# Key sums in blocks of 32 output rows, value rows paired across an expert pipeline, and a head norm by halves of the channels with GpSimd's power

## The chip, the cores and the metric

The kernel runs on the 8 cores of one Trainium2 chip. Each core computes one of the 8 batch rows and needs nothing from the others. The metric is device microseconds of the slowest core.

## The reference

Two layers on x of shape (8, 512, 256); each adds an attention and a feed-forward part to x. The change touches layer zero alone: a recurrence with 16 heads of K = 16 keys and 16 values, run forwards and backwards over the 512 tokens, beside a feed-forward part with 8 experts, of which each token takes two.

```python
def fwd_step(S, inp):
    rt, kt, vt, wt = inp
    S = jnp.exp(wt)[..., None] * S + kt[..., None] * vt[..., None, :]
    return (S, jnp.einsum('bhk,bhkv->bhv', rt, S))
...
y = (y_f + y_b).transpose(1, 0, 2, 3).reshape(B, T, D)
y = y * jax.nn.sigmoid(dx @ gate_w + gate_b)
eps = 1e-05 * 8.0 ** 2
yg = y.reshape(B, T, H, K)
mu = yg.mean(-1, keepdims=True)
var = yg.var(-1, keepdims=True)
yn = ((yg - mu) / jnp.sqrt(var + eps)).reshape(B, T, D) * ln_w + ln_b
return yn * g @ Wo
```

## The kernel before

Channels lie on the 128 partitions (two halves c of 128 = 8 heads x 16 keys), tokens along the free axis. `layer_zero` first makes r, k, v, w, g and the gate by matmuls on split f16 halves (to about 66 us), then runs two things side by side in a loop over 30 steps s, written out per engine:

- **The experts.** 15 jobs j of 128 token rows, two steps each. TensorE's order in step s is `up(s)` (L1046), `turn_tokens` in even steps (L1081), `down(s//2-1, s%2)` (L1072), `turn_hidden(s-1)` (L1057). ScalarE makes the silu (L838) and copies out of PSUM (L845, L854, L860), VectorE multiplies in `product(s)` (L671). `turn_hidden(s-1)` waits for `product(s-1)`. Jobs 8 to 14 take weights by an index, and GpSimd gathers them (`gather_weights`, L475 and L479) into one of three buffers, which is free when job j-3 has used it.
- **The recurrence.** 16 groups n: half c = n // 8 and two value rows. For a group VectorE multiplies k by the replicated values (`outer`, L681), does two pairs of scans (L692 forwards, L694 backwards), adds both ways (`sum_ways`, L699) and multiplies by r (`weigh`, L705). That is three pieces: a pair, a pair, and sum, outer of the next group and weigh. VectorE runs piece 2s, `product(s)`, piece 2s+1 in step s, so 48 pieces fill 24 steps (`Y_FROM` = 24). TensorE then sums over the keys of each head in `sum_keys(n)` (L1092), two matmuls of 128x512 with a 128-column window of a 0/1 matrix, added up over 8 groups in PSUM bank 7.
- **Behind the recurrence.** `gate_y(c)` (L711) gates a half out of bank 7, in steps 13 and 25. With both halves there, TensorE turns y to token rows (`turn_y`, steps 25 and 26), ScalarE copies it (L940), VectorE centres all 16 heads (L719, L723, step 26) and sums squares (L728, L730, step 27), ScalarE takes the root (L944, with a table load before and after it), VectorE the reciprocal and the product (step 28), TensorE turns back (`turn_yn`, L1112, steps 29 and 30), ScalarE applies ln_w and ln_b (L948), VectorE g, and `mixer_out` (L1120) multiplies by Wo behind the last `down`.
- **Work for layer one.** In steps 22 to 25 (`FFN1_STEPS`) its first weights pass through the buffer of the replicated values: a load of 768 KB on SP's queue (`load_ffn1`, L377), ScalarE's f16 copy (L936) and GpSimd's difference (L510), in GpSimd's order between the gathers of weights. Then SP loads `down1` and the constants (`load_consts1`).

At the end GpSimd waits for all stores of y and issues eight gathers (L489); VectorE adds them to x with the residual, and layer one begins. Each queue (SP's DMA issues too) keeps its written order. Memory of layer one's `consts1` holds r, k, w and v until the last weigh.

## Time and profile before

| | us |
|---|---|
| three runs shown: median, lowest, highest | 427.29, 417.44, 428.83 |
| the profiled execution | 417.73 |
| its span on the slowest core (core 3) | 416.0 |
| the spans of the eight cores | 407.6 to 416.0 |
| busy: TensorE | 355.1 (85%) |
| busy: VectorE | 278.6 (67%) |
| busy: ScalarE | 154.6 (37%) |
| busy: GpSimd | 80.2 (19%) |

The profile is one execution, taken on the slowest core, and times in it count from the span's start. An engine's row says how long it worked, not that it was needed then: what a change is worth is read from the stretch in which it lies. The stretches here are the projections (0 to 66 us), scans with experts (66 to about 208), the rest of the experts with the head norm (to 249), the gathers of the outputs (to 266), and layer one (to 416). Matmuls are pipelined, and their ends are modelled.

### The profile page before, as it was taken

The numbers are of one execution on the slowest core, as the hardware profiler recorded it, in microseconds if no ns is written. First come the engines' busy times: TensorE is split into PE (matmuls) and PEld (weight loads), VectorE is DVE, ScalarE is ACT, GpSimd is POOL, SyncE is SP. The second block draws the span as 40 slices with busy tenths as digits, with TensorE's granted clock in tenths as the row PEclk, the third lists the DMA queues.
The fourth block names the chain that finished last, engine by engine and source line by source line (L and its number), as shares of the span: only waits on it lengthen the run. The fifth ranks groups of instructions, "written<-read, shape, count | busy, mean of one in ns | idle before, by whom it ended". The sixth has DMA issues, their size and how long they took to land. (4 is left out here: it accounts for less than half of the span.)

```text
span 416.0 us, 5443 instructions; the slowest of 8 cores (407.6 to 416.0 us)
## 1 busy us (share of the span) xinstructions
PE 355.1 (85%) x1928; PEld 216.3 (52%) x1928; DVE 278.6 (67%) x439; ACT 154.6 (37%) x302; POOL 80.2 (19%) x80
## 2 busy tenths in 40 slices
PE   0885688989999999999869793299999999998996
PEld 0521235655666656666446472145534445867675
DVE  3879755999999999999912433649895334166012
ACT  1352363222212222122423430074386554366751
POOL 3375520000001222122474006330000000030000
PEclk9995699999999999999997897578999999999999
DMA  6995778899998899993499912100000000000001
GB/s 167 249 296 205 176 140 238 234 294 212 275 298 247 250 240 254 337 261 148 154 269 314 321 54 77 36 0 2 0 2 2 2 2 0 2 0 2 2 2 52
DMA packets 22107, 60.48 MB, mean 145 GB/s; under 512 B 6256, under 2 KB 12944, under 8 KB 20032
## 3 DMA queue, kind: packets, MB, share of 16 engines
q1 hardware_dynamic: 18864, 42.09, 36.9%
q0 software_dynamic: 2784, 17.70, 13.9%
q8 instruction: 16, 0.26, 0.3%
q10 hardware_dynamic: 432, 0.34, 0.3%
q14 instruction: 11, 0.09, 0.1%
HBM read 54.08 MB, written 6.03 MB: 144 GB/s over the span
## 5 line engine op out<-in xcount | busy, mean ns | idle before, releaser
L1046 PE MATMUL b_bank<-b_up_w,b_xgT 128*128 128x384 f32 (+2 forms) x300 | 83.2, 426 | 7.2 <-DMA b_up_w<-in_ffn_up,b_weight_row 6.6
L1046 PEld LDWEIGHTS b_bank<-b_up_w,b_xgT 128*128 128x128 f32 x300 | 55.2, 196 | 35.4 <-issue 11.5
L1072 PE MATMUL b_bank<-b_down_w,b_work 128*128 128x256 f32 x180 | 47.9, 394 | 0.3
L838 ACT ACTIVATE b_work<-b_bank 128x384 f32<-128x384 f32 (+1 forms) x30 | 13.9, 463 | 80.6 <-PE b_bank L1046 80.6
L1627 ACT ACTIVATE b_prob<-b_bank 128x384 f32<-128x384 f32 (+1 forms) x72 | 35.4, 542 | 14.5 <-PE b_bank L1809 14.3
L692 DVE TENSOR_TENSOR_SCAN b_fwd<-consts,b_kv 128x512 f32<-128x512 f32 x32 | 38.8, 1213 | 0.0
L694 DVE TENSOR_TENSOR_SCAN b_bwd<-b_kv,consts 128x511 f32<-128x511 f32 x32 | 38.3, 1196 | 0.0
L1072 PEld LDWEIGHTS b_bank<-b_down_w,b_work 128*128 128x128 f32 x180 | 31.2, 192 | 9.4 <-issue 6.3
L1092 PE MATMUL b_bank<-b_fwd,b_key_sum 128*128 128x512 f32 x64 | 30.9, 606 | 6.0 <-DVE b_fwd L705 6.0
L1706 PE MATMUL b_bank<-b_xh,ffn 128*128 128x512 f16 x96 | 31.5, 392 | 0.0
L671 DVE TENSOR_TENSOR b_work<-b_work,b_bank 128x384 f32<-128x384 f32 (+1 forms) x30 | 15.2, 506 | 24.0 <-ACT b_work L838 23.9
L1805 PE MATMUL b_bank<-b_qT,b_kz 96*128 96x192 f16 (+4 forms) x128 | 27.3, 273 | 2.2 <-ACT b_prob L1627 2.0
L964 PE MATMUL b_bank<-b_work 128*128 128x512 f16 x66 | 21.0, 487 | 5.2 <-issue 3.5
L1809 PE MATMUL b_bank<-consts 128*128 128x128 bf16 (+1 forms) x128 | 23.9, 230 | 0.0
L1759 PE MATMUL b_bank<-ffn,b_hid 128*128 128x256 f32 x96 | 22.7, 382 | 0.0
L699 DVE TENSOR_TENSOR b_fwd<-b_fwd,b_bwd 128x1024 f32<-128x1024 f32 x16 | 21.8, 1365 | 0.3
L845 ACT ACTIVATE b_work<-b_bank 128x384 f32<-128x384 f32 x30 | 14.7, 491 | 19.6 <-PE b_bank L1057 18.3
L681 DVE TENSOR_TENSOR b_kv<-consts,b_v_rep 128x1024 f32<-128x1024 f32 x16 | 19.5, 1219 | 3.5 <-ACT b_g L883 3.5
L475 POOL DMA_INDIRECT b_up_w<-in_ffn_up,b_weight_row x7 | 8.6, 1234 | 68.4 <-PE b_bank L1046 67.0
L479 POOL DMA_INDIRECT b_down_w<-in_ffn_down,b_weight_row x7 | 12.4, 1777 | 44.5 <-PE b_bank L1072 43.9
L1805 PEld LDWEIGHTS b_bank<-b_qT,b_kz 96*128 96x128 f16 x128 | 12.3, 97 | 16.4 <-ACT b_prob L1627 11.1
L1821 PE MATMUL b_bank<-b_prob,b_v 128*32 128x64 f32 (+5 forms) x352 | 20.1, 325 | 0.4 <-ACT b_prob L1627 0.2
(254 smaller groups left out, 560.9 us busy)
## 6 DMA issues: line engine op xcount, KB each, us to landing
b_up_w<-in_ffn_up SPq DMA_DIRECT2D x8, 1408.0 KB, 8.9
b_v_rep<-scratch_v SPq DMA_DIRECT2D x128, 64.0 KB
b_down_w<-in_ffn_down SPq DMA_DIRECT2D x8, 768.0 KB, 11.3
b_v_rep<-in_ffn_up SPq DMA_DIRECT2D x4, 768.0 KB, 6.7
scratch_xg<-b_zeros SPq DMA_DIRECT2D x1, 1920.0 KB, 14.5
b_xg<-scratch_xg SPq DMA_DIRECT2D x15, 128.0 KB
scratch_yg<-b_work SPq DMA_DIRECT2D x15, 128.0 KB
ffn<-in_ffn_down SPq DMA_DIRECT2D x1, 1536.0 KB, 19.1
```

The costliest lines, as they stand in the source:

```text
L692: dve.tensor_tensor_scan(fwd[:, n % 2, j, :], w[:, c, :], kv[:, n % 2, j, :], 0.0, ALU.mult, ALU.add).then_inc(scanned, 1)
L694: dve.tensor_tensor_scan(bwd[:, j, T - 2::-1], kv[:, n % 2, j, T - 1:0:-1], w[:, c, T - 1:0:-1], 0.0, ALU.add, ALU.mult).then_inc(scanned, 1)
L699: dve.tensor_tensor(fwd[:, n % 2], fwd[:, n % 2], bwd[:], ALU.add).then_inc(summed, 1)
L964: ins = pe.matmul(ps, ww, vv, start=first and n == 0, stop=last and n == 2)
L1046: ins = pe.matmul(ps[:, to:to + size], xgT[:, j % 2, c], up_w[:, j % NW, c, first:first + size], start=c == 0, stop=c == C2 - 1)
L1072: ins = pe.matmul(bank[6][:, 0:D], hidT[0:size, j % 2, m], down_w[0:size, j % NW, m], start=m == 0, stop=m == HT0 - 1)
L1092: ins = pe.matmul(bank[7][:], key_sum[:, K - 1 - value:K - 1 - value + P], fwd[:, n % 2, j], start=value == 0, stop=value == K - 1)
L1627: act.activation(prob[i % 2][:, heads[0]:heads[0] + len(heads), 0:width], src, ACT.Exp, scale=0.25).then_inc(s["exp_out"], 1)
L1706: ins = pe.matmul(ps, w, v, start=first and n == 0, stop=last and n == 2)
L1759: ins = pe.matmul(bank[4 + t // 2][:, t % 2 * D:t % 2 * D + D], hid[:, m, cols], down1[:, m], start=n == 0, stop=n == MT1 - 1)
L1805: pe.matmul(ps, kz[0:R6, h, i * P:(i + 1) * P], qT[0:R6, 2 * j + h // 2, start:start + width], start=True, stop=False)
L1809: ins = pe.matmul(ps[:, 0:masked], identb, mask[:, 0:masked], start=False, stop=True)
```

## The change

**Key sums.** The 0/1 matrix becomes 56 columns wide, and `sum_keys` writes blocks of 32 rows of bank 7. A block holds 4 value rows x 8 heads. A group's two value rows were 2q and 2q+1; now they are q and q+8, whose blocks differ by two strips. So y's rows lie by value and head; the columns of gate_w and Wv are put in fitting order when they are split into f16 halves (strided reads), the gate's bias is loaded in that order by a small DMA of its own (`gate_b`), and ScalarE's copy after `turn_y` puts the heads back in order.

**Head norm by halves.** `HALF_MADE = [13, 25]`: after `gate_y(c)` TensorE turns that half in the same step, VectorE centres it and makes its variance one step later and normalises it two steps later. The factors are var to the power -0.5 on GpSimd (`head_factors`, a tensor_tensor of 128x32), half 0 ahead of the gather for job 10, half 1 behind the last gather. ScalarE's root and its table loads, and VectorE's reciprocal, go. `TURN_BACK = [26, 27]`; `mixer_out` moves from behind the last step into step 30.

**FFN1.** `FFN1_STEPS` becomes 24 to 27, and the difference moves from GpSimd to VectorE, behind `product(s)`. `down1` is loaded in step 15.

**Zero fill.** The expert rows in DRAM are zeroed from VectorE's `bwd` by pieces of 4 KB and 3 KB instead of from a tile of zeros by 1 KB; the first scan waits for these loads.

```diff
-        FFN1_STEPS = [Y_FROM + n for n in (-2, -1, 0, 1)]
+        FFN1_STEPS = [Y_FROM + n for n in (0, 1, 2, 3)]
+        HALF_MADE = [13, Y_FROM + 1]
+        TURN_BACK = [Y_FROM + 2, Y_FROM + 3]
+        NH = TT * HC
...
-        key_sum = sb("key_sum", [P, P + K - 1])
+        KEPT = 3 * HC
+        key_sum = sb("key_sum", [P, KEPT + HC + KEPT])
...
+        y_tok = [xnT[:, c].rearrange("p (n d) -> p n d", d=K) for c in range(C2)]
+        y_sq = tw[:].rearrange("p (n d) -> p n d", d=K)
...
+        split_to["gate"] = tuple(x.rearrange("p c (o v h) -> p (c o) v h", **by_value) for x in weight_halves["gate"])
+        weights["gate"] = weights["gate"].rearrange("p c (o h v) -> p (c o) v h", **by_value)
+        split_to["v"] = tuple(x.rearrange("p c (m q j) -> p (c m) q j", **by_pair) for x in weight_halves["v"])
+        weights["v"] = weights["v"].rearrange("p c (m j q) -> p (c m) q j", **by_pair)
...
-                sp.dma_start(keep["down1"], a["ffn1_down"]).then_inc(consts1_in, 16)
...
+                if s == 15:
+                    sp.dma_start(keep["down1"], a["ffn1_down"]).then_inc(consts1_in, 16)
...
-            for s in range(STEPS + 2):
-                j, odd = divmod(s + 3, 2)
-                if odd == 0 and E0 <= j < NJ:
-                    gather_weights(j)
-                if s in FFN1_STEPS:
-                    i = FFN1_STEPS.index(s)
-                    pool.wait_ge(ffn1_h_made, i + 1)
-                    pool.tensor_tensor(FFN1[i][2], stage1[:, i % 2], FFN1[i][1], ALU.subtract).then_inc(ffn1_l_made, 1)
+            def head_factors(c):
+                pool.wait_ge(var_made, 2 + c)
+                pool.tensor_tensor(gn[:, 2, c * NH:(c + 1) * NH], gn[:, 1, c * NH:(c + 1) * NH], gn[:, 3, 0:NH], ALU.pow)\
+                    .then_inc(rstd_made, 1)
+
+            for j in range(E0, NJ):
+                if 2 * j - 5 > HALF_MADE[0] and 2 * j - 7 <= HALF_MADE[0]:
+                    head_factors(0)
+                gather_weights(j)
+            head_factors(1)
             gather_outputs()
...
+                for c in range(C2):
+                    if s == HALF_MADE[c] + 1:
+                        center_heads(c)
+                        variance_heads(c)
+                    if s == HALF_MADE[c] + 2:
+                        norm_heads(c)
+                if s in FFN1_STEPS:
+                    i = FFN1_STEPS.index(s)
+                    dve.wait_ge(ffn1_h_made, i + 1)
+                    dve.tensor_tensor(FFN1[i][2], stage1[:, i % 2], FFN1[i][1], ALU.subtract).then_inc(ffn1_l_made, 1)
+                for c in range(C2):
+                    if s == TURN_BACK[c] + 1:
+                        gate_heads(c)
...
                 for j in range(VQ):
-                    value = q * VQ + j
-                    ins = pe.matmul(bank[7][:], key_sum[:, K - 1 - value:K - 1 - value + P], fwd[:, n % 2, j],
-                                    start=value == 0, stop=value == K - 1)
+                    rows, at = divmod(q + j * (K // VQ), 4)
+                    ins = pe.matmul(bank[7][32 * rows:32 * rows + 32], key_sum[:, KEPT - HC * at:KEPT - HC * at + 32],
+                                    fwd[:, n % 2, j], start=at == 0, stop=at == 3)
...
+            def turn_y(c):
+                pe.wait_ge(y_made, c + 1)
                 for t in range(TT):
...
+            def turn_back(c):
+                pe.wait_ge(yn_made, c + 1)
+                pe.wait_ge(yt_out, C2 + c)
...
             def mixer_out():
                 pe.wait_ge(y_gated_made, C2)
-                pe.wait_ge(prod_made, STEPS)
+                pe.wait_ge(prod_made, STEPS - 1)
...
+                if s in HALF_MADE:
+                    turn_y(HALF_MADE.index(s))
+                if s in TURN_BACK:
+                    turn_back(TURN_BACK.index(s))
+                if s == STEPS:
+                    mixer_out()
```

On GpSimd, before, from the gather for job 12 to the gathers of the outputs (L475 and L479 are a job's two weight gathers, L510 FFN1's difference):

```order
L475 DMA b_up_w<-in_ffn_up,b_weight_row 128x2816
L479 DMA b_down_w<-in_ffn_down,b_weight_row 128x1536
L510 TENSOR_TENSOR ffn<-b_v_rep,ffn 128x1536
L475 DMA b_up_w<-in_ffn_up,b_weight_row 128x2816
L479 DMA b_down_w<-in_ffn_down,b_weight_row 128x1536
L510 TENSOR_TENSOR ffn<-b_v_rep,ffn 128x1536 x2
L475 DMA b_up_w<-in_ffn_up,b_weight_row 128x2816
L479 DMA b_down_w<-in_ffn_down,b_weight_row 128x1536
L510 TENSOR_TENSOR ffn<-b_v_rep,ffn 128x1536
L489 DMA b_fwd<-scratch_yg,b_slot_id 128x256 x8
```

The four differences have left GpSimd's queue. The same place in the changed kernel (L489 and L493 are the weight gathers, L519 the power, L503 the gathers of the outputs):

```order
L489 DMA b_up_w<-in_ffn_up,b_weight_row 128x2816
L493 DMA b_down_w<-in_ffn_down,b_weight_row 128x1536
L489 DMA b_up_w<-in_ffn_up,b_weight_row 128x2816
L493 DMA b_down_w<-in_ffn_down,b_weight_row 128x1536
L519 TENSOR_TENSOR b_gn<-b_gn 128x32
L503 DMA b_fwd<-scratch_yg,b_slot_id 128x256 x8
```

Nothing stands between the gathers of jobs 13 and 14 now, and the second power is the last thing before the outputs.

On VectorE, in the changed kernel, steps 14 and 15, from the last operation of weigh(9) to the sum of group 10 (L736 to L749 centre half 0 and make its variance, L753 normalises it, L686 is the product, L709 and L711 the scans, L716 the sum):

```order
L722 TENSOR_TENSOR b_fwd<-b_fwd,consts 128x1024
L736 TENSOR_REDUCE b_gn<-b_xnT 128x32
L738 TENSOR_SCALAR b_gn<-b_gn 128x32
L740 TENSOR_TENSOR b_xnT<-b_xnT,b_gn 128x512
L745 TENSOR_TENSOR b_tw<-b_xnT 128x512
L747 TENSOR_REDUCE b_gn<-b_tw 128x32
L749 TENSOR_SCALAR b_gn<-b_gn 128x32
L709 SCALAR_TENSOR_TENSOR b_fwd<-consts,b_kv 128x512
L711 SCALAR_TENSOR_TENSOR b_bwd<-b_kv,consts 128x511
L686 TENSOR_TENSOR b_work<-b_work,b_bank 128x320
```

Before, the scans stood right behind the weigh in this place; the six rows between are new, and the norm stands one pair of scans later.

On TensorE, the end of layer zero before (L1112 is the turn back, L1057 `turn_hidden`, L1072 `down`, L1120 `mixer_out`):

```order
L1112 MATMUL b_bank<-ident,b_kv 128x128 x4
L1072 MATMUL b_bank<-b_down_w,b_work 128x256 x3
L1057 MATMUL b_bank<-ident,b_work 128x128 x2
L1057 MATMUL b_bank<-ident,b_work 64x128
L1112 MATMUL b_bank<-ident,b_kv 128x128 x4
L1072 MATMUL b_bank<-b_down_w,b_work 128x256 x3
L1120 MATMUL b_bank<-b_rwkv_wo,b_kv 128x256 x8
```

The changed kernel there (L1080 `turn_hidden`, L1095 `down`, L1137 `mixer_out`):

```order
L1080 MATMUL b_bank<-ident,b_work 128x128 x3
L1095 MATMUL b_bank<-b_down_w,b_work 128x256 x3
L1080 MATMUL b_bank<-ident,b_work 128x128 x2
L1080 MATMUL b_bank<-ident,b_work 64x128
L1137 MATMUL b_bank<-b_rwkv_wo,b_y 128x256 x8
L1095 MATMUL b_bank<-b_down_w,b_work 128x256 x3
```

The turns back have gone to steps 26 and 27, and `mixer_out` stands ahead of the last `down`.

## Rows read from the trace of the kernel before

**Rows 1.** Spans and mean granted TensorE clock of two cores

```profile
core 2: 407.6 us, clock 0.954
core 3: 416.0 us, clock 0.938
```

**Rows 2.** Busy time by stretch, core 3, the scans

```profile
core 3: us, PE busy (x) PEld busy (x) DVE busy (x) ACT busy (x) POOL busy (x), PEclk, DMA share, GB/s
100.00:140.00 40.00, 39.19 (x158) 25.56 (x157) 39.93 (x41) 8.68 (x20) 1.14 (x1) 1.00 0.94 283
```

**Rows 3.** Timeline of VectorE, core 3: start, us, instruction, idle before

```profile
87.94 1.22 DVE L692 TENSOR_TENSOR_SCAN b_fwd<-consts,b_kv 128x512 f32<-128x512 f32 x1
...
90.30 1.22 DVE L699 TENSOR_TENSOR b_fwd<-b_fwd,b_bwd 128x1024 f32<-128x1024 f32 x1
...
93.72 0.55 DVE L671 TENSOR_TENSOR b_work<-b_work,b_bank 128x384 f32<-128x384 f32 x1
```

**Rows 4.** Timeline of TensorE, core 3, key sums (x counts weight loads too)

```profile
199.62 1.88 PE L1092 MATMUL b_bank<-b_fwd,b_key_sum 128*128 128x512 f32 x4
201.34 2.74 PE L1046 MATMUL b_bank<-b_up_w,b_xgT 128*128 128x384 f32 x8
...
208.43 1.98 PE L1092 MATMUL b_bank<-b_fwd,b_key_sum 128*128 128x512 f32 x4 [1.93 <-DVE b_fwd L705]
```

**Rows 5.** Timelines of GpSimd and of VectorE, core 3, steps 22 and 23

```profile
202.93 3.10 POOL L510 TENSOR_TENSOR ffn<-b_v_rep,ffn 128x1536 f16<-128x1536 f32 x1 [12.08 <-ACT ffn L936]
206.19 1.77 POOL L475 DMA_INDIRECT b_up_w<-in_ffn_up,b_weight_row  x1 [0.15 <-issue]
...
203.21 0.49 DVE L671 TENSOR_TENSOR b_work<-b_work,b_bank 128x320 f32<-128x320 f32 x1 [0.90 <-ACT b_work L838]
203.61 3.50 DVE L699 TENSOR_TENSOR b_fwd<-b_fwd,b_bwd 128x1024 f32<-128x1024 f32 x1
```

**Rows 6.** Timeline of TensorE, core 3, steps 26 to the end

```profile
218.88 5.49 PE L1046 MATMUL b_bank<-b_up_w,b_xgT 128*128 128x384 f32 x8 [3.68 <-DMA b_up_w<-in_ffn_up,b_weight_row]
...
239.79 2.50 PE L1046 MATMUL b_bank<-b_up_w,b_xgT 128*128 128x320 f32 x12
...
247.36 1.76 PE L1072 MATMUL b_bank<-b_down_w,b_work 128*128 128x256 f32 x6
249.04 3.72 PE L1120 MATMUL b_bank<-b_rwkv_wo,b_kv 128*128 128x256 f32 x16
```

**Rows 7.** Timelines of GpSimd and VectorE, core 3: first output gather, powers

```profile
252.01 0.97 POOL L489 DMA_INDIRECT b_fwd<-scratch_yg,b_slot_id  x1 [23.57 <-DMA scratch_yg<-b_work]
...
263.20 0.89 POOL L514 TENSOR_TENSOR rstd<-var,minus_half 128x3 f32<-128x3 f32 x1 [1.54 <-DVE var L760]
266.89 0.55 POOL L1286 TENSOR_TENSOR rstd<-var,minus_half 128x1 f32<-128x1 f32 x1 [2.80 <-POOLq L122]
...
263.47 1.07 DVE L766 SCALAR_TENSOR_TENSOR x_tok<-b_fwd,b_w_sel,x_tok 128x256 f32<-128x256 f32 x2 [0.35 <-DMA b_fwd<-scratch_yg,b_slot_id]
```

**Rows 8.** Timeline of TensorE, core 3, layer one: a matmul to 32 partitions

```profile
306.64 1.06 PE L1821 MATMUL b_bank<-b_prob,b_v 128*32 128x512 f32 x8
307.64 0.34 PE L1805 MATMUL b_bank<-b_qT,b_kz 96*128 96x384 f16 x1
```

**Rows 9.** Timeline of VectorE, core 3: gate_y and a small operation

```profile
210.45 0.69 DVE L711 SCALAR_TENSOR_TENSOR b_y<-b_gate,b_bank 128x512 f32<-128x512 f32 x1 [1.61 <-PE b_bank L1092]
...
228.44 0.20 DVE L721 TENSOR_SCALAR b_gn<-b_gn 128x64 f32<-128x64 f32 x1
```

**Rows 10.** TensorE after an idle: timeline of core 5, stretch of core 3

```profile
220.24 0.81 PE L1102 MATMUL b_bank<-ident,b_y 128*128 128x128 f32 x4 [3.61 <-ACT b_kv L940]
220.84 4.04 PE L1046 MATMUL b_bank<-b_up_w,b_xgT 128*128 128x320 f32 x12
...
220.00:222.00 2.00, 2.00 (x4) 1.03 (x4) 0.00 (x0) 0.00 (x0) 0.00 (x0) 0.50 1.04 312
```

**Rows 11.** Tile b_v_rep: loads of FFN1 by issue to landing; timeline of ScalarE's copy

```profile
DMA to landing us min/median/max: 5.1/6.7/11.4
...
223.77 1.48 ACT L936 ACTIVATE ffn<-b_v_rep 128x1536 f16<-128x1536 f32 x1 [8.06 <-DMA b_v_rep<-in_ffn_up]
```

More of the change, by code:

```diff
@@ L448, in low_weight @@
                 pool.wait_ge(weight_h_made, SPLIT.index(what) + 1)
-                high, low = weight_halves[what]
+                high, low = split_to[what]
                 pool.tensor_tensor(low, weights[what], high, ALU.subtract).then_inc(weight_l_made, 1)
@@ L690, in scan @@
                     dve.wait_ge(summed, n)
+                else:
+                    dve.wait_ge(xg_zeroed, 16 * 2)
                 for j in some:
@@ L722, in center_heads, with variance_heads, norm_heads, gate_heads @@
                 own.settle()
-                own.add(dve.tensor_tensor(y_tok, y_tok, total.rearrange(each, o=1).broadcast_to([P, TT * H, K]), ALU.subtract))
+                own.add(dve.tensor_tensor(y_tok[c], y_tok[c], total.rearrange(each, o=1).broadcast_to([P, NH, K]), ALU.subtract))
                 own.settle()
-            def sum_squares():
+            def variance_heads(c):
+                squares = gn[:, 1, c * NH:(c + 1) * NH]
+                own.add(dve.tensor_tensor(y_sq, y_tok[c], y_tok[c], ALU.mult))
                 own.settle()
-                own.add(dve.tensor_tensor(y_sq, y_tok, y_tok, ALU.mult))
+                own.add(dve.reduce_sum(squares, y_sq, AX))
                 own.settle()
-                dve.reduce_sum(gn[:, 2], y_sq, AX).then_inc(var_made, 1)
-            def norm_heads():
-                dve.wait_ge(yt_out, 3)
-                own.add(dve.reciprocal(grstd, gn[:, 3]))
-                own.settle()
-                dve.tensor_tensor(y_tok, y_tok, grstd.rearrange(each, o=1).broadcast_to([P, TT * H, K]), ALU.mult)\
-                   .then_inc(yn_made, 1)
-            def gate_heads():
-                for c in range(C2):
-                    dve.wait_ge(yt_out, c + 4)
-                    dve.tensor_tensor(y_gated[:, c], y_gated[:, c], g[:, c], ALU.mult).then_inc(y_gated_made, 1)
+                dve.tensor_scalar(squares, squares, 1.0 / K, 1e-5 * 8.0 ** 2, ALU.mult, ALU.add).then_inc(var_made, 1)
+            def norm_heads(c):
+                dve.wait_ge(rstd_made, 2 + c)
+                dve.tensor_tensor(y_tok[c], y_tok[c], gn[:, 2, c * NH:(c + 1) * NH].rearrange(each, o=1)
+                                  .broadcast_to([P, NH, K]), ALU.mult).then_inc(yn_made, 1)
+            def gate_heads(c):
+                dve.wait_ge(yt_out, C2 + c + 1)
+                dve.tensor_tensor(y[:, c], y[:, c], g[:, c], ALU.mult).then_inc(y_gated_made, 1)
             def residual():
@@ L778, in piece @@
                     weigh(n)
+            dve.wait_ge(mixer_in, 16 * 6)
+            dve.tensor_scalar(gate_b[:], gate_b[:], 0.5, None, ALU.mult).then_inc(vec_ready, 1)
             rank_scores()
@@ L788, in _ @@
             dve.wait_ge(late_in, 16 * 4)
-            dve.tensor_copy(key_sum[:], key_sum_in[:]).then_inc(key_sum_made, 1)
+            own.add(dve.memset(key_sum[:], 0.0))
+            own.settle()
+            dve.tensor_copy(key_sum[:, KEPT:KEPT + HC].rearrange("p (h o) -> p h o", o=1),
+                            key_sum_in[:, K - 1:K - 1 + P].rearrange("p (h v) -> p h v", v=K)[:, :, 0:1]).then_inc(key_sum_made, 1)
             dve.wait_ge(unit_out, unit_end["g"])
@@ L825, in high_weight @@
                 act.wait_ge(weight_in[what], 16)
-                act.activation(weight_halves[what][0], weights[what], ACT.Copy).then_inc(weight_h_made, 1)
+                act.activation(split_to[what][0], weights[what], ACT.Copy).then_inc(weight_h_made, 1)
             def high_mixed(i):
@@ L872, in unit @@
                 if what == "gate":
-                    ins = act.activation(gate[:, c], ps, ACT.Tanh, bias=vecs[:, 9, c:c + 1], scale=0.5)
+                    ins = act.activation(gate[:, c], ps, ACT.Tanh, bias=gate_b[:, c:c + 1], scale=0.5)
                 elif what == "tw":
```

103 lines of the change are left out of this document (39 added, 64 removed).

## The prediction

> **What bounds the kernel now.** I read the cores first [rows 1]: the program's time is that of its slowest core, core 3, with 416.0 us, while core 2 needs 407.6 at nearly the same clock. The profiled execution took 417.73 us, so 1.7 us lie around the span. The three runs shown have a median of 427.29 and a lowest of 417.44; my sum is made against 417.73, and the median stands 2.3% above it.
>
> Then the busy time of the engines by stretch [rows 2]. From 66 to 203 us layer zero runs its scans beside the experts: in the 40 us from 100 on, VectorE is busy 39.93 and TensorE 39.19. Both look full, but the ends of matmuls are modelled, so I looked at VectorE's order in time [rows 3]: a pair of scans takes 2.36 us from start to start, the three wide operations after it (sum, outer, weigh) 3.42, and nothing is idle between. TensorE does wait, 1.93 us before the last key sum and in smaller pieces before others [rows 4]. VectorE bounds this stage, TensorE is close behind.
>
> Third, the end of the stage [rows 5]. GpSimd waits 12.08 us for the first FFN1 half (L510) and only then issues the weights of job 13, at 206.19. While L510 runs (202.93 to 206.03), VectorE's sum (L699) takes 3.50 instead of its usual 1.22 us, and the product before it came 0.90 late. TensorE then stands 3.68 us for those weights, and the eight instructions behind that wait take 5.49 instead of 2.74 us [rows 4, 6]. The last `down` ends at 249.12 (247.36 + 1.76), `mixer_out` (L1120, 3.72 us) runs behind it, and GpSimd's eight gathers of the outputs begin at 252.01 [rows 7]. They pace VectorE up to layer one, which the change leaves alone. So the number to follow is the end of the last `down`.
>
> **The change part by part.** *Key sums in blocks of 32.* Today a group's two matmuls of 128x512 hold TensorE 1.72 us from start to start (199.62 to 201.34) [rows 4]. After it the two write different strips of 32 partitions. The nearest rows are layer one's attend (L1821), four matmuls of the same 512 columns and type, each to 32 partitions: 1.00 us from its start to that of the next work [rows 8], so they go side by side. I take 0.92 for two; 16 x 0.8 = 12.8 us of TensorE. On the path this is 0, because VectorE covers it: the wait of 1.9 us becomes 2.7. If the two did not go side by side, TensorE would be where it was, some 1.8 us later at the end of the stage.
>
> *Half the head norm inside the scans.* VectorE gets, in steps 14 and 15, five operations on 128x512 and two on 32 columns. A 128x512 operation takes 0.69 and a small one 0.20 [rows 9], so 5 x 0.69 + 2 x 0.2 = 3.9 us, all on the bound engine. Nothing hides it.
>
> *TensorE's turn of y in step 13.* It now waits for `gate_y(0)`, which VectorE does after a pair of scans and a triple. From `product(12)` on that is 0.5 + 2.3 + 3.4 + 0.7 = 6.9 us; TensorE has about 3 of work left: an idle of 3.7 to 4.2 us in a place where the kernel before has none. Other idles tell the price: 3.61 us on core 5 is followed by an odd `up` of 4.04 instead of 2.50 us [rows 6, 10], 3.68 us on core 3 by an even one of 5.49 instead of 2.74 [rows 4, 6], and the granted clock of that stretch is 0.50, the lower level [rows 10]. VectorE needs `up(14)` about 5 us after `gate_y(0)`; at the high level it is there after 3.5, at the low one after 6.5. I take 0.7 us lost, between 0 and 1.9.
>
> *Power on GpSimd.* The factors of a half are one power of 128x32. Before has powers of one and of three columns, 0.55 and 0.89 us [rows 7]: 0.17 per column on 0.38, so 32 columns give 0.38 + 32 x 0.16 = 5.5 us. The lower bound is the power of one column, 0.55, if further columns cost next to nothing (L510 does 1536 plain ones in 3.10 [rows 5]); I take 5.5, since the rows of the same operation rise by the column. For half 0 GpSimd is free only when `down(6,1)` has ended and its gather is issued, so `norm_heads(0)` comes 1.2 us late (0 to 3).
>
> *FFN1's low halves on VectorE, two steps later.* GpSimd is no longer held, so 2.3 us of the port's stall and the 0.9 of the late product go [rows 5], and job 13's weights are issued some 10 us earlier against their need; the idle of 3.68 goes with them. What is late next is the load of FFN1 itself.
>
> The stage: 3.9 + 0.7 + 1.2 - 2.3 - 0.9 = +2.6. The last weigh ends at 211.0 instead of 208.4.
>
> *The tail.* The first FFN1 load is issued after `store_y(10)`, about 5.5 us before that, and lands a median 6.7 after its issue [rows 11]: 212.2. ScalarE's copy 1.5, VectorE's subtraction of 1536 columns 1.75 (from 1.22 for 1024 and 0.69 for 512 [rows 3, 9]), `gate_y(1)` 0.7, `product(25)` 0.5: 216.6. The second load may take the 11.4 of the row, landing at 217.3; copy, subtraction and product end at 221.0. Six operations of centring and variance 3.3: 224.3. Power 5.5, norm 0.7: 230.5. TensorE has by then waited nearly 5 us. Turn back 0.45; then `up(28)` and its step 4.3 and the rest as in [rows 6] from 239.79 to 249.12 without the two turns, 8.4: 243.7. `mixer_out` now stands ahead of the last `down`, not behind it: 3.4, so 247.1. The idle of nearly 5 us puts `up(28)` and the turn at the low level, +3.0, of which 2.75 as behind core 3's 3.68 us [rows 4, 6] and the rest for the turn: 250.1 against 249.1. The rest is as before: the gathers begin behind the last `down` in both.
>
> The sum: 417.73 + 1.0 = 418.7, I say 418.6. Everything else I cost at nothing: the strided splits of gate and v (both engines do them ahead of matmuls that wait for other operands), one small load, the zero fill from another tile, and `down1` in step 15, whose cover is that all loads are issued two to three steps ahead.
>
> **The rivals.** *GpSimd's power holds VectorE (slower).* L699 shows that a GpSimd operation holds back a VectorE one with two inputs in SBUF for its whole length [rows 5]. The place is step 15, where the second pair of scans would wait out the power, 4.9 us instead of 1.2 (+3.7), and step 27, where FFN1's third subtraction (1.75) and a product (0.4) fall behind it (+2.1). It decides from about 2 us of power upward and gives 418.6 + 5.8 = 424.4. Against it: at 263.47 VectorE starts a two-input operation 0.27 us into a power of 0.89 and is not held [rows 7]. The power may read its inputs at once and compute afterwards; 32 columns need not behave so.
>
> The Trainium skill, "SBUF — State Buffer", section "Who interferes with whom", says that a VectorE instruction with two SBUF inputs and a GpSimd one that reads SBUF exclude each other, and whoever is second waits for the whole instruction. By that rule the time would be the rival's; L699 agrees with it, the row at 263.47 does not.
>
> *The power is cheap.* If it cost 1 us or less: -1.2 in the stage, -3.3 in the tail (the third subtraction then stands in front), and no long idle, -3.0: 411.1. For it speaks only that three points make a short line.
>
> *TensorE was the bound.* Then the 12.8 us come through and the time is near 406. Against it: VectorE's 39.93 of 40.
>
> *Transfers.* `down1` is 1.5 MB more in a stage that already moves 283 GB/s [rows 2]; if VectorE had to wait for all of it, 5.4 us: 424.
>
> *The pair is serial* (the change does not do what it says): +1.8, 420.4.
>
> **How the numbers follow.** Forecast 0.44, power holds VectorE 0.24, cheap power 0.14, transfers 0.06, serial pair 0.06, TensorE the bound 0.06. A measurement of this kernel tells about 2% from no change. Faster by more than that (under 409.4) are the TensorE case and a good quarter of cheap power with some of the forecast's edge: 0.12. Slower (over 426.1) are a third of the hold, and tails of transfers and of the forecast: 0.15. The rest, 0.73, is within 2%. The forecast's own range is 414 (no clock loss) to 422. The whole one goes from 409.5, cheap power, to 431: the hold with a low clock ends at 426, and the same kernel's runs reach 428.8, on which scale my 418.6 is 428.
>
> **What would show it.** Right: the key sum's next work 0.9 us after it; VectorE still without idle from 66 to 200; two powers of 5 to 6 us; an idle of TensorE near 4 us in step 13 and near 5 before the second turn back, each with matmuls at the low level; no wait for job 13's weights; the last `down` near 250. Wrong: a scan of 5 us beside the power (hold), a power under 2 us, VectorE waiting for `v_rep`, or the last `down` before 245 or after 254.

## The result, and the profile after

The changed kernel takes 426.14 us in its profiled execution, against 417.73 before. Over repeated runs the ratio to before is 1.0269, with a 95% interval of 1.0196 to 1.0341. Made again beside later experiments, with `down1` moved (which turned out to cost nothing there), it was 1.0292 (1.0260 to 1.0325). It is slower by 2 to 3%, where I forecast no change that can be measured. In some executions the cores of a die are granted a lower clock whatever the kernel; such runs, and in the means below such cores (mean granted clock under 0.90), are left out throughout.

The cores after, the slowest and one of the two fastest:

```profile
core 4: 424.4 us, clock 0.919
core 5: 416.9 us, clock 0.934
```

Before, seven of eight cores stood between 407.6 and 411.1 and one at 416.0 [rows 1]. After, all are at 416.9 or more, so this is no accident of one core. I cut the span of every core at three marks that both traces have: the first scan, the end of the last weigh, and the end of the last `down`. "Scans" is the stretch between the first two marks, "tail" the one between the last two. The means over the eight cores:

| us | to first scan | scans | tail | rest | span |
|---|---|---|---|---|---|
| before | 65.6 | 141.4 | 37.8 | 165.8 | 410.5 |
| after | 66.1 | 144.4 | 43.9 | 166.7 | 421.1 |

The loss, 10.5 us before rounding, is 0.5 + 3.0 + 6.1 + 0.9, so more than half of it lies in the tail. On the slowest cores it is 2.3 + 2.6 + 3.3 + 0.2 = 8.4: core 3 of before had its own stall of 3.68 us [rows 6] and the longest tail of its eight (40.7), which makes the tail's share look small.

**TensorE, core 4 after.** Timeline rows: start, us, instruction, and in brackets its idle time before and who ended it.

```profile
148.25 1.12 PE L1122 MATMUL b_bank<-ident,b_y 128*128 128x128 f32 x4 [3.47 <-DVE b_y L728]
149.16 3.71 PE L1069 MATMUL b_bank<-b_up_w,b_xgT 128*128 128x384 f32 x8
...
207.07 1.05 PE L1115 MATMUL b_bank<-b_fwd,b_key_sum 128*32 128x512 f32 x4
208.06 2.85 PE L1069 MATMUL b_bank<-b_up_w,b_xgT 128*128 128x384 f32 x8
...
220.91 0.66 PE L1122 MATMUL b_bank<-ident,b_y 128*128 128x128 f32 x4 [2.05 <-DVE b_y L728]
...
238.18 1.11 PE L1129 MATMUL b_bank<-ident,b_xnT 128*128 128x128 f32 x4 [7.61 <-DVE b_xnT L753]
239.08 4.81 PE L1069 MATMUL b_bank<-b_up_w,b_xgT 128*128 128x384 f32 x8
...
252.18 3.62 PE L1137 MATMUL b_bank<-b_rwkv_wo,b_y 128*128 128x256 f32 x16
255.64 1.65 PE L1095 MATMUL b_bank<-b_down_w,b_work 128*128 128x256 f32 x6
```

A key sum's pair now takes 0.99 us to the next work (207.07 to 208.06) where it took 1.72 [rows 4]. The wait for job 13's weights [rows 6] is gone. The turn of y in step 13 waits 3.47 us, and the second turn back waits 7.61, with the `up` behind it at 4.81 instead of 2.75 us, at a granted clock of 0.50 (238 to 240), the level of 1.2 GHz:

```profile
238.00:240.00 2.00, 1.82 (x6) 1.52 (x7) 2.00 (x3) 0.67 (x1) 0.00 (x0) 0.50 0.02 8
```

The last `down` ends at 257.3, not 249.1.

**What the 7.61 us wait for.** VectorE, core 4, behind the last weigh:

```profile
218.50 1.76 DVE L829 TENSOR_TENSOR ffn<-b_v_rep,ffn 128x1536 f16<-128x1536 f32 x1 [4.84 <-ACT ffn L961]
...
224.99 1.76 DVE L829 TENSOR_TENSOR ffn<-b_v_rep,ffn 128x1536 f16<-128x1536 f32 x1 [3.74 <-ACT ffn L961]
226.66 0.55 DVE L686 TENSOR_TENSOR b_work<-b_work,b_bank 128x384 f32<-128x384 f32 x1
227.13 0.68 DVE L736 TENSOR_REDUCE b_gn<-b_xnT 128x32 f32<-128x512 f32 x1
...
230.23 0.18 DVE L749 TENSOR_SCALAR b_gn<-b_gn 128x32 f32<-128x32 f32 x1
230.32 1.75 DVE L829 TENSOR_TENSOR ffn<-b_v_rep,ffn 128x1536 f16<-128x1536 f32 x1
...
237.43 0.69 DVE L753 TENSOR_TENSOR b_xnT<-b_xnT,b_gn 128x512 f32<-128x512 f32 x1 [4.96 <-POOL b_gn L519]
```

It stands still twice for a copy on ScalarE (4.84 and 3.74 us) and once for the power (4.96). ScalarE's copies wait for the loads:

```profile
216.98 1.48 ACT L961 ACTIVATE ffn<-b_v_rep 128x1536 f16<-128x1536 f32 x1 [3.71 <-DMA b_v_rep<-in_ffn_up]
...
223.47 1.48 ACT L961 ACTIVATE ffn<-b_v_rep 128x1536 f16<-128x1536 f32 x1 [3.75 <-DMA b_v_rep<-in_ffn_up]
```

SP issues the first two parts one behind the other, at 207.48 and 207.95 on this core and at 196.26 and 196.64 on core 3 before. Their times from issue to landing, core 4 after and then core 3 before (shortest, median, longest of the two):

```profile
DMA to landing us min/median/max: 9.5/12.5/15.5
```

```profile
DMA to landing us min/median/max: 5.1/5.8/6.6
```

The stretches in which these two were under way, in the same order (columns as in [rows 2]; the last two are the busy share of the DMA engines and GB/s):

```profile
208.00:224.00 16.00, 13.44 (x59) 8.54 (x58) 8.38 (x10) 4.25 (x8) 4.30 (x2) 1.00 0.91 287
```

```profile
196.00:203.00 7.00, 7.00 (x29) 4.40 (x28) 6.31 (x7) 1.63 (x2) 0.07 (x1) 1.00 0.63 226
```

Before, no gather of weights was under way beside the first two loads. Two steps later they fall beside two gathers, which GpSimd issued at 206.94 and 208.19 (its timeline). The 11.4 us in [rows 11] belong to the fourth load of before: SP issued it at 212.34, and it stood beside job 13's gathers already, with the DMA engines at 1.00 from 212 to 224.

**GpSimd, core 4 after**, the two powers:

```profile
161.00 6.01 POOL L519 TENSOR_TENSOR b_gn<-b_gn 128x32 f32<-128x32 f32 x1
...
230.50 6.90 POOL L519 TENSOR_TENSOR b_gn<-b_gn 128x32 f32<-128x32 f32 x1 [9.42 <-DVE b_gn L749]
```

And VectorE beside the first of them:

```profile
161.65 1.21 DVE L711 TENSOR_TENSOR_SCAN b_bwd<-b_kv,consts 128x511 f32<-128x511 f32 x1
...
164.29 1.19 DVE L711 TENSOR_TENSOR_SCAN b_bwd<-b_kv,consts 128x511 f32<-128x511 f32 x1
167.04 0.69 DVE L753 TENSOR_TENSOR b_xnT<-b_xnT,b_gn 128x512 f32<-128x512 f32 x1 [1.55 <-POOL b_gn L519]
```

The scans keep their length (1.19 to 1.21), and the norm waits 1.55 us for the power.

### The profile page after: what moved, and what is told of

It is laid out like the page before. It is cut to its first block and busy times, and to the rows that moved or that the text cites. A ratio compares the mean times of both kernels' runs of the same rounds, so it can differ in the third digit from the quotient of the medians.

```text
span 424.4 us, 5454 instructions; the slowest of 8 cores (416.9 to 424.4 us)
## 1 busy us (share of the span) xinstructions
PE 344.2 (81%) x1928; PEld 206.8 (49%) x1928; DVE 282.0 (66%) x451; ACT 152.5 (36%) x299; POOL 83.8 (20%) x78
## 5 line engine op out<-in xcount | busy, mean ns | idle before, releaser
L1069 PEld LDWEIGHTS b_bank<-b_up_w,b_xgT 128*128 128x128 f32 x300 | 54.1, 197 | 34.9 <-issue 18.0
L1095 PE MATMUL b_bank<-b_down_w,b_work 128*128 128x256 f32 x180 | 47.6, 392 | 0.6 <-ACT b_work L870 0.6
L1645 ACT ACTIVATE b_prob<-b_bank 128x384 f32<-128x384 f32 (+1 forms) x72 | 35.4, 541 | 14.5 <-PE b_bank L1827 14.3
L709 DVE TENSOR_TENSOR_SCAN b_fwd<-consts,b_kv 128x512 f32<-128x512 f32 x32 | 38.8, 1213 | 0.0
L711 DVE TENSOR_TENSOR_SCAN b_bwd<-b_kv,consts 128x511 f32<-128x511 f32 x32 | 38.3, 1197 | 0.0
L1095 PEld LDWEIGHTS b_bank<-b_down_w,b_work 128*128 128x128 f32 x180 | 30.8, 189 | 8.7 <-issue 5.0
L1115 PE MATMUL b_bank<-b_fwd,b_key_sum 128*32 128x512 f32 x64 | 17.7, 633 | 9.6 <-DVE b_fwd L722 9.6
L489 POOL DMA_INDIRECT b_up_w<-in_ffn_up,b_weight_row x7 | 11.3, 1610 | 68.0 <-PE b_bank L1069 66.3
L493 POOL DMA_INDIRECT b_down_w<-in_ffn_down,b_weight_row x7 | 13.1, 1872 | 58.1 <-PE b_bank L1095 58.1
L987 PE MATMUL b_bank<-b_work 128*128 128x512 f16 x66 | 19.2, 453 | 5.9 <-POOL b_work L473 5.1
L686 DVE TENSOR_TENSOR b_work<-b_work,b_bank 128x384 f32<-128x384 f32 (+1 forms) x30 | 15.2, 506 | 8.0 <-ACT b_work L863 8.0
L1823 PEld LDWEIGHTS b_bank<-b_qT,b_kz 96*128 96x128 f16 x128 | 12.3, 97 | 16.4 <-ACT b_prob L1645 11.1
L716 DVE TENSOR_TENSOR b_fwd<-b_fwd,b_bwd 128x1024 f32<-128x1024 f32 x16 | 19.5, 1222 | 0.2
```

The lines of the kernel that those rows point to most:

```text
L709: dve.tensor_tensor_scan(fwd[:, n % 2, j, :], w[:, c, :], kv[:, n % 2, j, :], 0.0, ALU.mult, ALU.add).then_inc(scanned, 1)
L711: dve.tensor_tensor_scan(bwd[:, j, T - 2::-1], kv[:, n % 2, j, T - 1:0:-1], w[:, c, T - 1:0:-1], 0.0, ALU.add, ALU.mult).then_inc(scanned, 1)
L716: dve.tensor_tensor(fwd[:, n % 2], fwd[:, n % 2], bwd[:], ALU.add).then_inc(summed, 1)
L1069: ins = pe.matmul(ps[:, to:to + size], xgT[:, j % 2, c], up_w[:, j % NW, c, first:first + size], start=c == 0, stop=c == C2 - 1)
L1095: ins = pe.matmul(bank[6][:, 0:D], hidT[0:size, j % 2, m], down_w[0:size, j % NW, m], start=m == 0, stop=m == HT0 - 1)
L1645: act.activation(prob[i % 2][:, heads[0]:heads[0] + len(heads), 0:width], src, ACT.Exp, scale=0.25).then_inc(s["exp_out"], 1)
```

## The experiments

Sixteen kernels ran, e9 being the changed one again. Their numbers first, so that each can be read against the others. "Scans", "tail" and "span" are means over the cores of the profiled execution as above. The ratio is to before on the same chip, with its 95% interval; where there is none, the lowest time stands beside the median of before in that call.

| kernel | scans | tail | span | ratio or lowest |
|---|---|---|---|---|
| before | 141.4 | 37.8 | 410.5 | |
| changed | 144.4 | 43.9 | 421.1 | 1.027 (1.020 to 1.034) |
| changed again (e9) | 144.3 | 43.6 | 421.3 | 428.2 / 416.9 |
| e13 `down1` late | 144.3 | 43.3 | 419.3 | 1.029 (1.026 to 1.033) |
| e1 loads early | 144.1 | 38.5 | 415.4 | 418.4 / 416.6 |
| e2 product for power | 142.6 | 39.0 | 413.5 | 1.003 (1.001 to 1.006) |
| e5 root on ScalarE | 142.7 | 40.5 | 415.5 | 421.7 / 416.8 |
| e4 `mixer_out` last | 144.2 | 40.1 | 415.9 | 424.4 / 416.6 |
| e8 wide key sums | 144.7 | 41.2 | 418.0 | 1.024 (1.019 to 1.028) |
| e3 before with blocks | 141.2 | 38.0 | 410.6 | 1.003 (0.998 to 1.007) |
| e6 = e5 + e1 + e4 | 142.7 | 37.3 | 412.4 | 1.003 (0.997 to 1.009) |
| e7 = e6, half 0 in the tail | 143.7 | 35.2 | 411.0 | 1.009 (1.003 to 1.015) |
| e12 = e7, late copies | 145.7 | 35.1 | 411.6 | 1.005 (1.001 to 1.009) |
| e10 = e12, `down1` late | 138.6 | 34.3 | 404.1 | **0.981 (0.977 to 0.984)** |
| e11 = e10, wide key sums | 138.5 | 37.2 | 407.3 | 0.988 (0.984 to 0.992) |
| e14 = e10 with powers | 138.4 | 40.4 | 410.2 | 414.3 / 416.6 |
| e15 = e10, loads late | 138.5 | 39.3 | 409.4 | 0.996 (0.988 to 1.004) |
| e16 = e10, half 0 in scans | 142.7 | 34.0 | 407.5 | 0.987 (0.980 to 0.993) |

**e1: the first two FFN1 loads two steps earlier.**

```diff
-                if s + 1 in FFN1_STEPS[:2]:
-                    load_ffn1(FFN1_STEPS.index(s + 1))
+                if s + 3 in FFN1_STEPS[:2]:
+                    load_ffn1(FFN1_STEPS.index(s + 3))
```

> The changed kernel with one edit: the first two FFN1 loads stand in SyncE's queue two steps earlier, where the kernel before has them; copies and subtractions stay. Theory (late loads): in the changed kernel they are issued at 207.5 and land about 217 and 223, beside the weights of job 13, while DMA is 0.97 busy. Issued near 197 they land by 206, the first subtraction runs right behind the last weigh, turn_y(1) at 218.9 instead of 220.9, centring starts at 223 instead of 227.1, and everything behind it moves by about 4 us: 422.1 for 426.1, ratio to before about 1.017. Rival (the power and TensorE pace the tail anyway, or the earlier loads only displace other transfers): within 1 us of 426.1, ratio 1.025 or more.

The mean tail fell from 43.9 to 38.5, and its spread over the cores from 39.8 to 46.0 became 37.9 to 40.5. The theory stands, with 5.4 us instead of 4. The loads go out at 200.3 to 203.5, not near 197, because `load_ffn1(0)` waits for the last `outer`. The second one takes 9.8 to 13.3 us where the changed kernel's takes 14.0 to 17.6, so the earlier issue and the shorter transfer both count. The second power also takes 5.46 on six of the eight cores, where in the changed kernel it does on one and takes 6.90 on the others; part of the 5.4 us is that. On core 1, ScalarE copies the first part without having waited for the load, and the power runs alone:

```profile
209.24 1.48 ACT L961 ACTIVATE ffn<-b_v_rep 128x1536 f16<-128x1536 f32 x1
```

```profile
222.63 5.45 POOL L519 TENSOR_TENSOR b_gn<-b_gn 128x32 f32<-128x32 f32 x1 [6.97 <-DVE b_gn L749]
```

**e2: a multiplication in the power's place** (`ALU.pow` becomes `ALU.mult` in `head_factors`; the kernel leaves the root out).

> The changed kernel with GpSimd's operation of 128x32 as a multiplication instead of a power; it leaves the root out. Theory (the power is the wait of the tail): the power of 6.9 us becomes about 0.4, norm_heads(1) starts at 232.5 behind the third subtraction instead of 237.4, TensorE's idle falls from 7.6 to about 2.5 us, so up(28) and the turn stay at the high clock level (another 2.4), and the 1.5 us in step 15 go too: 8.9 in all, 417.3 for 426.1, ratio to before near 1.006. Rival (FFN1's loads pace the tail whatever the power does): at most 3 us, 423 or more, ratio at least 1.018.

Scans 1.8 us shorter, tail 4.9 shorter, ratio 1.003: the theory, a little under its size (7.6 of the mean span, 8.9 expected). So e1 and e2 each take away most of the tail's loss alone. My reading is that loads, centring, power and norm form one chain, and TensorE loses only as much as that chain is longer than its own work; no run shows this by itself.

**e4: `mixer_out` behind the last `down`** (the call moves from step 30 to behind the loop).

> The changed kernel with mixer_out behind the last down, as before the change. Theory (order): the last down ends 3.4 us earlier, the outputs' gathers begin 3.4 us earlier, mixer_out runs beside them, 422.7 for 426.1, ratio to before about 1.019. Rival (the residual behind mixer_out is on the path, so the order doesn't matter): within 0.5 us of 426.1, ratio 1.026.

The mean tail is 3.8 us shorter and the rest 1.4 us (165.2 for 166.7), so the order costs what was forecast or a little more. The time didn't show it: the forecast ratio was 1.019, and the lowest time is 424.4. On one core of eight the first scan came 2.8 us later than in the mean, the second load took 17.7 us and the tail 44.4, and the slowest core is what counts. The rival can't be excluded by the times, only by the cores.

**e3 and e8: the key sums alone.** e3 gives the kernel before the new `sum_keys` of the diff above, with a window of the old matrix, and leaves out the new order of the rows. e8 gives the changed kernel 128 columns again:

```diff
-                    rows, at = divmod(q + j * (K // VQ), 4)
-                    ins = pe.matmul(bank[7][32 * rows:32 * rows + 32], key_sum[:, KEPT - HC * at:KEPT - HC * at + 32],
-                                    fwd[:, n % 2, j], start=at == 0, stop=at == 3)
+                    at = q + j * (K // VQ)
+                    ins = pe.matmul(bank[7][:], key_sum[:, KEPT - HC * at:KEPT - HC * at + P],
+                                    fwd[:, n % 2, j], start=at == 0, stop=at == K - 1)
```

> The kernel before with only the key sums in blocks of 32 output rows, pairs in two strips; it leaves out the new order of gate and value rows, so y's rows stand in another order than the later steps take them in. Theory (VectorE covers TensorE's gain): a pair takes 1 us instead of 1.72 and TensorE waits that much longer for weigh, VectorE's rows from the first scan to the last weigh stay at 141 us, the time within 1 us of before, ratio 1.000. Rival (TensorE was the bound): up to 12.8 us faster, ratio 0.97. Second rival (more idle of TensorE lowers its clock): slower by 1 to 3 us.

> The changed kernel with key sums of 128 output columns again, one matmul behind the other (1.7 us a pair instead of 1.0). Theory (VectorE bounds the scans, TensorE's gain is slack): scan stage 144.4 to 145.5, the last key sum 0.7 later in the tail, ratio to before 1.027 to 1.030. Rival (TensorE's gain pays for the half norm in the scans): scan stage at least 3 us longer, ratio 1.035 or more.

Neither moves the scans beyond 0.3 us. What became of TensorE's gain is seen in its waits from 66 to 208 us, on core 1 of before and then of e3 (who waited for whom: us in total, times, longest):

```profile
PE b_bank L1092 <- DVE b_fwd L705: 6.0, 8, 1.9
```

```profile
PE b_bank L1093 <- DVE b_fwd L706: 12.7, 7, 2.2
```

The time saved has become waiting for weigh. e8's tail is 2.7 us shorter than the changed kernel's, which no theory said (0.7 later was forecast). The traces say where: the second FFN1 load lands 11.1 to 14.5 us after its issue, in the changed kernel 14.0 to 17.6 (seven cores each; the eighth's landing is not recorded). Why it lands sooner beside the slower key sums stays open. So the new key sums may cost the changed kernel something in the tail, by way of these loads, that their own rows don't show.

**e5: the root back on ScalarE.**

```diff
-                dve.tensor_scalar(squares, squares, 1.0 / K, 1e-5 * 8.0 ** 2, ALU.mult, ALU.add).then_inc(var_made, 1)
+                dve.reduce_sum(squares, y_sq, AX).then_inc(var_made, 1)
...
+                own.add(dve.reciprocal(gn[:, 1, c * NH:(c + 1) * NH], gn[:, 2, c * NH:(c + 1) * NH]))
...
+                    if s == ROOT_AT[c]:
+                        act.wait_ge(var_made, 2 + c)
+                        act.activation(gn[:, 2, c * NH:(c + 1) * NH], gn[:, 1, c * NH:(c + 1) * NH], ACT.Sqrt,
+                                       bias=eps[:, 0:1], scale=1.0 / K).then_inc(rstd_made, 1)
```

> The changed kernel with the factors of each half made as the kernel before makes them: a root on ScalarE (with a table load) and a reciprocal of 128x32 on VectorE, instead of GpSimd's power. Theory (only the power's length matters): table load and root 1.6, reciprocal 0.2, so 1.8 us where the power takes 6.0 and 6.9; close to the run with a multiplication in its place, mean tail (last weigh to last down) near 40 instead of 43.9, scan stage 142.8 instead of 144.4, ratio to before 1.003 to 1.008. Rival (table loads on ScalarE delay silu and the copies, so the saving is lost): ratio 1.015 or more.

Scans 142.7 and tail 40.5 are as the theory had them. The times are inconclusive: a lowest of 421.7 is all that can be compared.

**e6: the three edits together.**

> The three edits together: root on ScalarE, first two FFN1 loads two steps earlier, mixer_out last. Theory (three separate causes in one chain): mean tail 31 us instead of 43.9 (TensorE's own work from the last weigh on is about 28), scan stage 142.8, ratio to before near 0.987. Rival (they overlap, one wait replaces the other): tail 36 or more, ratio 0.998 or more.

A miss: tail 37.3, ratio 1.003, which is the rival's. The next wait in line, on core 1 (ScalarE, then VectorE):

```profile
225.03 1.48 ACT L959 ACTIVATE ffn<-b_v_rep 128x1536 f16<-128x1536 f32 x1 [5.82 <-DMA b_v_rep<-in_ffn_up]
...
228.19 1.28 ACT L954 ACT_TABLE_LOAD   x1
229.48 0.32 ACT L954 ACTIVATE b_gn<-b_gn,b_eps 128x32 f32<-128x32 f32 x1
```

```profile
221.27 0.69 DVE L740 TENSOR_REDUCE b_gn<-b_tw 128x32 f32<-128x512 f32 x1
...
229.84 0.35 DVE L744 RECIPROCAL b_gn<-b_gn 128x32 f32<-128x32 f32 x1 [1.13 <-ACT b_gn L954]
```

The variance is there at 222, the root comes at 229.5: ScalarE stood waiting for the third FFN1 part, with silu, the copies and the root queued behind it.

**e7: half 0's head norm behind the last weigh**, on top of e6.

```diff
+        NORM_AT = [Y_FROM, Y_FROM + 2]
...
-                    if s == HALF_MADE[c] + 1:
+                    if s == NORM_AT[c]:
                         center_heads(c)
                         variance_heads(c)
-                    if s == HALF_MADE[c] + 2:
+                    if s == NORM_AT[c] + 1:
                         norm_heads(c)
```

> As the run with the three edits, and half 0's centring, variance and norm stand behind the last weigh (steps 24 and 25) instead of in steps 14 and 15. Theory (the 3.9 us of VectorE stand on the bound engine in the scans and are hidden in the tail): scan stage 139 us, under the 141.35 of before, tail still near 31, ratio to before near 0.978. Rival (the tail is VectorE's own chain, what leaves the scans comes back there): scan stage 139 but tail 34 or more, ratio 0.987.

A miss in the time: 1.009, above both the theory and the rival. The tail of 35.2 is the rival's. Two cores had the forecast scans of 138.5 and 138.6 (core 6 ended at 402.5 us), but three had 147 to 148. On those VectorE waits for value rows, up to 6.3 us at a time.

**e9, e10, e11, e12.** e9 is the changed kernel again. e10 adds two edits to e7; e12 has only the first of them; e11 is e10 with e8's key sums.

```diff
-        FFN1_STEPS = [Y_FROM + n for n in (0, 1, 2, 3)]
+        FFN1_STEPS = [Y_FROM + n for n in (0, 1, 4, 5)]
...
                 for name, source, *_ in CONSTS1:
                     sp.dma_start(keep[name], a[source]).then_inc(consts1_in, 16)
+                sp.dma_start(keep["down1"], a["ffn1_down"]).then_inc(consts1_in, 16)
...
-                if s == 15:
-                    sp.dma_start(keep["down1"], a["ffn1_down"]).then_inc(consts1_in, 16)
```

> The changed kernel as it is, beside the kernel before on this chip, as the measure for the others of this call. The first measurement gave 1.027; scan stage 144.4, tail 43.9 in the mean of the cores. The cores differ most in the tail (39.8 to 46.0), with the time at which FFN1's loads land beside job 13's weights; if that is chance of the transfers, the mean tail comes between 41 and 45 again and the ratio between 1.020 and 1.032.

> As the run with half 0 in the tail, with two more edits: down1 (1.5 MB) is loaded behind the other constants of layer one, as in the kernel before, and the third and fourth FFN1 parts are copied and subtracted in steps 28 and 29 instead of 26 and 27. Theory (transfers are late: with down1 in step 15 VectorE waited 3.5 and 4.9 us for value rows on some cores, and the third part's load holds ScalarE's silu of step 27 and with it the root): scan stage 139 us on all cores, tail near 31, ratio to before near 0.98. Rival (TensorE's clock and the scans set it, not the loads): scan stage 142 or more, ratio 1.00 or more.

> As the run with all five edits, but with key sums of 128 output columns, one matmul behind the other. It tells what the new key sums are worth once VectorE has no head norm in the scans. Theory (VectorE still bounds, TensorE had 1.9 us of wait a key sum): scan stage at most 1.5 us longer, ratio 0.005 above that run. Rival (with VectorE at 139 us TensorE becomes the bound): 3 us or more longer, ratio 0.008 or more above.

> As the run with all five edits, but with down1 in step 15 as the changed kernel has it. Theory (down1's 1.5 MB in the scans crowd the value rows): VectorE waits for value rows on some cores, their scan stage is 142 to 148 us and the slowest core and the time are 1 to 3% above the run with all five. Rival (the waits for value rows were chance): same as that run within 0.5%.

e10 is 1.9% faster than before and 4.5% faster than the change (0.9806 / 1.0269). Its scans are 138.3 to 139.8 on all cores, and its cores end at 402.0 to 406.5. The tail came out at 34.3, not 31. e12 is 2.5% slower than e10, as its theory had it, and the one edit between them is `down1`. VectorE's wait on its core 5, then the stretch from 160 to 200 there and in e10:

```profile
DVE b_kv L690 <- DMA b_v_rep<-scratch_v: 8.8, 2, 5.6
```

```profile
160.00:200.00 40.00, 36.40 (x151) 22.63 (x150) 33.83 (x34) 8.59 (x20) 10.46 (x6) 0.91 0.99 302
```

```profile
160.00:200.00 40.00, 39.55 (x175) 25.40 (x171) 39.90 (x41) 9.63 (x23) 14.30 (x8) 1.00 0.88 281
```

At 0.99 of the DMA engines VectorE is busy 33.83 us of 40, at 0.88 it is 39.90. It waits for value rows on seven of e12's eight cores and on none of e10's. e9 repeats the change's means (144.3 and 43.6), with a lowest time of 428.2. e11 keeps the scans at 138.5 and loses 2.9 us in the tail, ratio 0.0075 above e10: VectorE still bounds the scans, but TensorE goes into the tail later (turn of y on core 4 at 210.18 for 208.67). My theory put the loss in the wrong stretch.

**e13 to e16: what each cause costs alone.** e13 is the changed kernel with `down1` late. e14 is e10 with both powers on GpSimd, behind its weight gathers; e15 is e10 with e1's edit undone; e16 is e10 with `NORM_AT` undone.

> The changed kernel with down1 (1.5 MB) loaded behind the other constants of layer one instead of in step 15. Theory (down1 costs only where VectorE runs fast enough to want its value rows early; in the changed kernel VectorE never waited for them): scan stage 144.3, mean tail 42 to 44, ratio to before 1.020 to 1.030. Rival (down1 in the scans is a main cause of the slowdown, because it pushes weights and FFN1 loads back): mean tail 40 or less, ratio 1.015 or less.

> As the run with all five edits, but with GpSimd's powers for both halves, issued behind the last weights of the jobs, in place of ScalarE's root and VectorE's reciprocal. Theory (a power is 5.46 us, or 6.9 where VectorE's subtraction stands beside its start; a root with its table load 1.6 and a reciprocal 0.35): mean tail 3.5 to 5 us longer than 34.1, scan stage unchanged at 138.6, ratio to before 0.989 to 0.993. Rival (the tail is TensorE's own work now and hides the power): ratio 0.983 or less.

> As the run with all five edits, but with the first two FFN1 loads back where the changed kernel has them. Theory (they then land beside job 13's weights, behind the last weigh): first copies 3 to 8 us later than behind early loads, mean tail 37 to 39, with a spread of several us between the cores, ratio to before 0.990. Rival (with down1 out of the way the transfers have room): mean tail under 35.5, ratio 0.984 or less.

> As the run with all five edits, but with half 0's centring, variance and norm in steps 14 and 15 again. Theory (3.9 us of VectorE on the bound engine): scan stage 142.6 instead of 138.6, tail 34 or a little under, ratio to before 0.990. Rival (the tail gives the time back, since VectorE has 3.3 us less to do there): ratio 0.984 or less.

e13: no gain, 1.029, so `down1` costs nothing in the changed kernel, where VectorE waits for value rows on no core, with `down1` early or late. e14: tail +6.1, more than the 3.5 to 5 expected, since both turns back now wait for a power (1.82 and 6.55 us on core 0). e15: tail +5.0, spread over 34.3 to 43.3; its mean of 39.3 is just above the 37 to 39 expected. e16: scans +4.1. Of these three theories e16's holds with its size; those of e14 and e15 hold in direction, with the sizes low.

## Why the prediction was wrong

- **Key sums: right for the scans.** 0.99 us a pair (I took 0.92), no gain in the scans; e3 gives 1.003, and e8's scans are 0.3 longer. The rivals "TensorE was the bound" and "serial pair" fall. What the pairs do to FFN1's loads (e8) was in no term.
- **Half the head norm inside the scans, 3.9 us on the bound engine: right.** e16 against e10: 4.1.
- **Turn of y in step 13: right in kind, a little too dear.** Idle 3.47 (I said 3.7 to 4.2), the turn and the start of `up(14)` at a granted clock of 0.50, `up(14)` at 3.71 instead of 2.75, and VectorE waits 0.36 us for it where I took 0.7.
- **norm_heads(0) 1.2 late: right.** It waits 1.55; e2 puts the whole at 1.8.
- **The port's stall and the late product gone, -3.2: right.** e10, with no head norm in the scans, has them at 138.6, 2.8 under before.
- **The stage, +2.6: right.** 2.6 on the slowest cores, 3.0 in the mean.
- **The second power, 5.5 us: right in itself, mis-sized in its place.** Alone it takes 5.45 (e1). In the change it is 6.90 where it starts 0.18 us into VectorE's subtraction (seven of the eight cores), so 1.4 us were missing. The working took 0.16 us a column where its rows give 0.17, which would make 5.8; the 5.45 agree with the smaller figure. The rival "the power is cheap" falls.
- **"The first FFN1 load ... lands a median 6.7 after its issue" and "The second load may take the 11.4 of the row": this is the step that failed.** The issue was where I had it (5.7 us before the end of the last weigh; I said 5.5), but the loads took 9.5 and 15.5 us. The second is the one that counts: ScalarE's copy of it ended its wait at 223.5, where 217.3 and the 2.2 us by which the weigh was later make 219.5. Relative to the end of the last weigh, the product behind the second subtraction ended at 14.0 (227.2 less 213.2), where I had 10.0 (221.0 less 211.0). Both figures came from one row over four loads: the median of all, and the longest, which was the fourth's. The first two had taken 5.1 and 6.6 with no gather beside them, and I never looked at what stands beside them two steps later. The 11.4 had been measured beside gathers, with DMA at 1.00, and was still 4.1 too small for a pair of loads issued together. e1 and e15 price the place of these loads from both sides at 5.4 and 5.0 us of tail (e1's holds some of the power's 1.4).
- **`mixer_out` +3.4: right.** 3.46 on core 4 (252.18 to 255.64), and e4 shows 3.8.
- **The clock, +3.0: right, 0.5 too dear.** `up(28)` lost 2.06 and the turn 0.45 at the low level.
- **`down1` at no cost: right here (e13), for a wrong reason.** "All loads are issued two to three steps ahead" does not cover it: in e12 it costs 2.5%. The rival "transfers" had the right kind of cause and the wrong load.
- **Projections at nothing: 0.5 us in the mean.** Core 4 happened to be 2.3 later than core 3 of before. Which part of the edits costs the 0.5 wasn't tried.
- **The rival "GpSimd's power holds VectorE" fell, in its direction.** It was VectorE that held the power.

Against my chain the tail of core 4 is +4.0 (loads) + 1.4 (power) - 0.4 (all else) = +5.0 (44.1 instead of 39.1), and the first scan is 2.3 later. With the stage, which I had, that is the whole difference between 418.6 and 426.1. The last `down` ended at 257.3, past the 254 that I had named as a sign of being wrong. What I also missed is which core to measure against. Before, core 3 waits 3.68 us for job 13's weights and has a tail of 40.7. The others have tails of 36.7 to 38.0 and wait 0.2 to 2.7 us for those weights. They had less to gain from the stall's going, and lost by all the rest.

## What to carry to other kernels

A transfer's duration belongs to the stretch in which it was measured, and a median over several loads belongs to none. When a load is moved, read the time of that one load, and then what else is under way where it arrives. A faster engine only helps up to the next due time: moving 3.9 us off VectorE gained nothing until 1.5 MB of unrelated loads left the same stretch, and then the whole was 1.9% under before. Cut all cores' traces at the same marks and compare the means: this settles questions of 1% that the slowest core's time hides.
